# Relative attention: score products over the 32 rows of their own head instead of masked 128-row products

## The chip, the cores and the metric

The kernel runs on all 8 cores of one Trainium2 chip. Every core computes the first layer for all 8 sequences, each in an order of its own, and from the middle of the network on only its own sequence. The metric is the device time of the slowest core in microseconds, the median of several runs. A profile is taken of one further execution; its trace here is that of core 6, the slowest.

## What is computed

The model is a chain of four attention and four feed-forward layers, with a layer norm after each. The change touches the first attention alone, a relative attention over 16 heads of dimension 8 with 512 positions:

```python
q, k, val = heads(x @ Wq + bq), heads(x @ Wk + bk), heads(x @ Wv + bv)
pos = (_sinusoid_pos_emb(S, D) @ Wp + bp).reshape(S, H, P).transpose(1, 0, 2)
content_score = jnp.einsum('bhsp,bhtp->bhst', q + u, k)
pos_score = _relative_shift(jnp.einsum('bhsp,htp->bhst', q + v, pos))
weights = jax.nn.softmax((content_score + pos_score) / jnp.sqrt(jnp.float32(P)), axis=-1)
out = jnp.einsum('bhst,bhtp->bhsp', weights, val).transpose(0, 2, 1, 3).reshape(B, S, D) @ Wo + bo
```

All else stays as it is: the feed-forward layers, a softmax over the batch, a mixture of experts, a linear attention, six windowed layers and a gated retention layer.

## The kernel before, in words

`relative_attention` works through 128 heads (8 sequences of 16), each in four steps of 128 queries by 512 keys. The 16 heads of a sequence lie in 4 groups of 4 members. Of each group there is one tile of 128 rows: 32 rows to a member, that is 4 pieces of 8 dimensions, where the pieces are high and low halves in 16-bit floats, so that the 16-bit product comes out with the precision of 32 bits. `qu` and `qv` are the queries with the two biases, `kk` the keys, one tile to a group of heads.

Because a tile holds four heads, a product over its 128 rows would mix them. So the kernel before masks one operand. In the set-up, VectorE makes 16 position tables `pos`, one to a head, with the rows of the other three members zero (L807 to L811). During the work GpSimd makes a masked copy `own_k` of the keys for every head (`mask`, L875 to L880), in a ring of three tiles (`OWNS`), three heads ahead. The products then contract over all 128 rows.

For a head g and a step t these instructions follow one another:

- TensorE, `position` (L918, L919): two products, 128(t+1) and 640 - 128(t+1) columns, into `p_ps`, of which there is one only. They wait until the copy of the step before is done.
- ScalarE, `keep` (L1026): copies the 640 columns to `pc`, and after four steps `write` (L1032) sends the head (1280 KB) to a scratch in HBM on ScalarE's queue. SyncE reads it back on its own queue with a slanted pattern (`read`, L901, 1024 KB), which is the relative shift. Three `pc` tiles, five scratches and three `rel` tiles are in use in turns.
- TensorE, `content` (L929): one product of 512 columns into one of two `c_ps` tiles.
- VectorE, `score` (L1061): adds content and `rel` and takes the row's minimum; ScalarE, `exps` (L1019): the exponential.
- TensorE, `turn` (L937): four transposes of 128x128 in 32-bit floats, which VectorE copies out (`turned`, L1068).
- TensorE, `values` (L949): when the four heads of a group are done, four products of 32 output columns each, side by side in the array (128*32 in the profile), in every step of the next head; each is two instructions, eight to a step. So one head in four carries values products.

The order on TensorE is written out by hand (L973 to L985). In every step of round i: `content` of the next heads, `position` of head i+5, `turn` of head i (two steps late), `values` if the round carries them, and in the third step the round's shared jobs: projections of queries and keys for the next sequence (L958, L960, two instructions of 512 columns each), the values projection, the sums (L966) and the output projection (L970, eight instructions), all in 32-bit floats over the full array. ScalarE and VectorE have such lists too. Position products run five heads ahead of content, so the write and the read of a head have about three rounds' time.

GpSimd's list (L882 to L893) has for each round the mask of head i+3 and then the round's splits: `split` (L864, L873) makes the 16-bit pieces of `qu`, `qv` and `kk` from what ScalarE takes out of the projections (L993). The `k` split of the next sequence waits on `own_k_ready`, so that the old keys are no longer needed. `content` waits on `own_k_ready` (L926).

Of the kernel before, what the change touches and what calls it, by code (L numbers as in the profile page):

```python
# [7 lines left out]
F16 = mybir.dt.float16  # L8
ALU = mybir.AluOpType
ACT = mybir.ActivationFunctionType  # L10
AX = mybir.AxisListType
ts, ds = bass.ts, bass.ds
# [3 lines left out]
P = 128  # L16
B, S = 8, 512
# [4 lines left out]
H = 16  # L22
# [689 lines left out]
KEPT = 3  # L712
WIN = S + P
EXS = 3
OWNS = 3

LAG = 2
COPY_LAG = 3
# [32 lines left out]
def relative_attention(nc, m, tag, a, scratch):  # L751
# [5 lines left out]
    with nc.cleanup_on_exit():  # L757
# [4 lines left out]
        bo = sb("bo", [P, 1])  # L762
        bqu, bqv = sb("bqu", [P, GROUPS]), sb("bqv", [P, GROUPS])
        bqu_sum, bqv_sum = sb("bqu_sum", [P, GROUPS]), sb("bqv_sum", [P, GROUPS])
        pos = [sb(f"pos{h}", [P, S + 2], F16) for h in range(H)]
        lo_of_q, lo_of_k = marks[:, 0:1], marks[:, 1:2]
        bk = lambda j: cols[:, 3, j:j + 1]
        with nc.cleanup_on_exit():
            wp, feat = sb("wp", [P, GROUPS, P]), sb("feat", [P, S])
            full = [sb(f"pos_full{j}", [P, S]) for j in range(GROUPS)]  # L770
            high, split = ([sb(f"pos_{n}{j}", [P, S], F16) for j in range(GROUPS)] for n in ("high", "split"))
            pos_ps = [ps(f"pos{j}", [P, S]) for j in range(GROUPS)]
            loaded, bias_sum, bias_ready, pos_made, full_ready, high_ready, split_ready = (
                sem(n) for n in ("loaded", "bias_sum", "bias_ready", "pos_made", "full_ready", "high_ready", "split_ready"))
# [2 lines left out]
            with nc.Block() as block:  # L777
# [11 lines left out]
                @block.vector  # L789
                def _(dve):  # L790
                    dve.wait_ge(loaded, 16 * len(consts))
                    nc.vector.tensor_tensor(bqu_sum[:], cols[:, 0, :], cols[:, 1, :], ALU.add).then_inc(bias_sum, 1)
                    nc.vector.tensor_tensor(bqv_sum[:], cols[:, 0, :], cols[:, 2, :], ALU.add).then_inc(bias_sum, 1)
                    dve.wait_ge(bias_sum, 2)
                    nc.vector.tensor_scalar(bqu[:], bqu_sum[:], -inv_scale, None, ALU.mult).then_inc(bias_ready, 1)
                    nc.vector.tensor_scalar(bqv[:], bqv_sum[:], -inv_scale, None, ALU.mult).then_inc(bias_ready, 1)
                    for j in range(GROUPS):
                        dve.wait_ge(pos_made, j + 1)
                        nc.vector.tensor_scalar(full[j][:], pos_ps[j][:], cols[:, 4, j:j + 1], None, ALU.add).then_inc(full_ready, 1)
                    for j in range(GROUPS):  # L800
                        dve.wait_ge(full_ready, j + 1)
                        nc.vector.tensor_copy(high[j][:], full[j][:]).then_inc(high_ready, 1)
                    for j in range(GROUPS):
                        dve.wait_ge(high_ready, j + 1)
                        nc.vector.scalar_tensor_tensor(out=split[j][:], in0=high[j][:], scalar=lo_of_k, in1=full[j][:],
                                                       op0=ALU.mult, op1=ALU.add).then_inc(split_ready, 1)
                    for h in range(H):  # L807
                        nc.vector.memset(pos[h][:, 0:2], 0.0)
                        dve.wait_ge(split_ready, h // MEMBERS + 1)
                        nc.vector.tensor_scalar(pos[h][:, 2:], split[h // MEMBERS][:], marks[:, 2 + h % MEMBERS:3 + h % MEMBERS],  # L810
                                                None, ALU.mult)  # L811
                    dve.wait_ge(bias_ready, 2)

        qu, kk = ([sb(f"{n}{j}", [P, S], F16) for j in range(GROUPS)] for n in ("qu", "kk"))
        qv = [sb(f"qv{j}", [P, S + 2], F16) for j in range(GROUPS)]
        full, high = [sb(f"x{u}", [P, S]) for u in range(2)], [sb(f"high{u}", [P, S], F16) for u in range(2)]
        own_k = [sb(f"own_k{u}", [P, S], F16) for u in range(OWNS)]
        vals = [sb(f"vals{u}", [P, TB, (H + 1) * VC]) for u in range(2)]
        pc = [sb(f"pc{u}", [P, TB, WIN]) for u in range(KEPT)]
        rel = [sb(f"rel{u}", [P, TB, S]) for u in range(RINGS)]  # L820
# [7 lines left out]
        p_ps = ps("pps", [P, 2 * S])  # L828
        c_ps, t_ps = ([ps(f"{n}ps{u}", [P, S]) for u in range(2)] for n in ("c", "t"))
        o_ps, m_ps = ps("o", [P, S]), ps("m", [P, S])  # L830
        names = ("zeroed", "made", "used", "full_ready2", "high_ready2", "split_ready2", "vals_ready", "own_k_ready", "p_ready",
                 "pc_ready", "c_ready", "s_ready", "ex_ready", "t_ready", "et_ready", "pv_ready", "osb_ready", "ln_ready",
                 "rec_ready", "on_ready", "x_ready")
        zeroed, made, used, full_ready, high_ready, split_ready, vals_ready, own_k_ready, p_ready, \
            pc_ready, c_ready, s_ready, ex_ready, t_ready, et_ready, pv_ready, osb_ready, ln_ready, \
            rec_ready, on_ready, x_ready = (sem(n) for n in names)
        out_done = [sem(f"out_done{u}") for u in range(AHEAD)]
# [7 lines left out]
        with nc.Block() as block:  # L845
            @block.gpsimd
            def _(pool):
# [8 lines left out]
                def split(operand):  # L856
# [9 lines left out]
                    if b >= 1:  # L866

                        g = (b - 1) * H + MEMBERS * (j + 1)
                        if kind == "k":
                            pool.wait_ge(own_k_ready, g)  # L870
                        else:
                            pool.wait_ge(c_ready if kind == "qu" else p_ready, TB * g)
                    nc.gpsimd.tensor_tensor(dst[j][:, 0:S], full[n % 2][:], high[n % 2][:], ALU.add).then_inc(split_ready, 1)  # L873

                def mask(g):  # L875
                    b, j, c = head_of(g)
                    pool.wait_ge(split_ready, operand_at["k", b, j] + 1)
                    if g >= OWNS:
                        pool.wait_ge(c_ready, TB * (g - OWNS + 1))
                    nc.gpsimd.tensor_scalar(own_k[g % OWNS][:], kk[j][:], marks[:, 2 + c:3 + c], None, ALU.mult).then_inc(own_k_ready, 1)  # L880

                for i in range(first, last + 1):  # L882
                    if i >= 0 and i + OWNS < HEADS:
                        mask(i + OWNS)
                    for job in steps.get(i, ()):
                        if job[0] == "q":
                            split(("qu", *job[1:]))
                            split(("qv", *job[1:]))
                        elif job[0] == "k":
                            split(job)  # L890
                    if i == first:
                        for g in range(OWNS):
                            mask(g)  # L893

            @block.sync
            def _(sp):
# [12 lines left out]
            @block.tensor  # L909
            def _(pe):  # L910
                def position(g, t):
                    b, j, _ = head_of(g)
                    if t == 0:
                        pe.wait_ge(split_ready, operand_at["qv", b, j] + 1)
                    if TB * g + t >= 1:
                        pe.wait_ge(pc_ready, TB * g + t)
                    own = P * (t + 1)
                    nc.tensor.matmul(p_ps[:, S - own:S], qv[j][:, t * P:(t + 1) * P], pos[g % H][:, 2 + S - own:2 + S], start=True, stop=True)  # L918
                    nc.tensor.matmul(p_ps[:, S:S + WIN - own], qv[j][:, t * P + 1:(t + 1) * P + 1], pos[g % H][:, 1:1 + WIN - own],  # L919
                                     start=True, stop=True).then_inc(p_ready, 1)  # L920

                def content(g, t):
                    b, j, _ = head_of(g)
                    if t == 0:
                        pe.wait_ge(split_ready, operand_at["qu", b, j] + 1)
                        pe.wait_ge(own_k_ready, g + 1)  # L926
                    if TB * g + t >= 2:
                        pe.wait_ge(s_ready, TB * g + t - 1)
                    nc.tensor.matmul(c_ps[t % 2][:], qu[j][:, ts(t, P)], own_k[g % OWNS][:], start=True, stop=True).then_inc(c_ready, 1)  # L929

                def turn(g, k):
                    if k == 0:
# [1410 lines left out]
```

## Time and profile before

| | |
|---|---|
| Median of 3 runs (lowest, highest) | 2871.56 us (2862.41, 2886.21) |
| The profiled execution's own time | 2846.84 us |
| Its span, core 6 (all cores 2810.8 to 2844.8) | 2844.8 us |
| Mean granted TensorE clock on core 6, as a share of 2.4 GHz | 0.915 |
| Busy: TensorE, VectorE, ScalarE, GpSimd | 76%, 67%, 62%, 45% of the span |
| Moved by DMA | 377.42 MB, mean 133 GB/s |

The page's rows give an instruction's line, engine and operation, output and inputs by the program's names, shapes, a count, the busy time and the mean duration of one, and the engine's idle time before them with what ended it. "128*128" is the part of TensorE's array that a product uses, rows by columns. Matmuls are pipelined: their recorded durations overlap, and what one holds of the array is read from the distance of the starts. The profiled execution is 0.9% under the median of the runs.

### The profile page before, as it was taken

The numbers are of one execution on the slowest core, as the hardware profiler recorded it, in microseconds if no ns is written. First come the engines' busy times: TensorE is split into PE (matmuls) and PEld (weight loads), VectorE is DVE, ScalarE is ACT, GpSimd is POOL, SyncE is SP. The second block draws the span as 40 slices with busy tenths as digits, with TensorE's granted clock in tenths as the row PEclk, the third lists the DMA queues.
The fourth block names the chain that finished last, engine by engine and source line by source line (L and its number), as shares of the span: only waits on it lengthen the run. The fifth ranks groups of instructions, "written<-read, shape, count | busy, mean of one in ns | idle before, by whom it ended". The sixth has DMA issues, their size and how long they took to land. (4 is left out here: it accounts for less than half of the span.)

```text
span 2844.8 us, 49660 instructions; the slowest of 8 cores (2810.8 to 2844.8 us)
## 1 busy us (share of the span) xinstructions
PE 2172.9 (76%) x17282; PEld 1261.9 (44%) x17330; DVE 1911.2 (67%) x3203; ACT 1752.4 (62%) x3536; POOL 1288.7 (45%) x837
## 2 busy tenths in 40 slices
PE   3688888788888887577777777695878888798855
PEld 1244444344444442344444444373655555465532
DVE  1377676667767674299999999324856758576641
ACT  1678777778878765466666666333756656565512
POOL 3344544445454413288888888101423425233220
PEclk7799999999999998799999999796989989899966
DMA  1899999999999980111111100202222222223100
GB/s 54 270 311 318 313 297 303 301 292 320 325 310 314 314 273 3 24 25 13 28 13 28 13 13 2 63 10 83 58 78 71 68 65 71 70 51 88 31 6 19
DMA packets 191108, 377.42 MB, mean 133 GB/s; under 512 B 19718, under 2 KB 38028, under 8 KB 188940
## 3 DMA queue, kind: packets, MB, share of 16 engines
q1 hardware_dynamic: 123276, 206.46, 26.9%
q10 hardware_dynamic: 67584, 167.78, 17.5%
q8 instruction: 140, 2.29, 0.3%
q14 instruction: 108, 0.88, 0.1%
HBM read 161.84 MB, written 168.03 MB: 116 GB/s over the span
## 5 line engine op out<-in xcount | busy, mean ns | idle before, releaser
L673 POOL TENSOR_TENSOR l1a_prob<-l1a_ex,l1a_rec 128x1024 f32<-128x1024 f32 x256 | 514.8, 2011 | 105.0 <-ACT l1a_rec L641 105.0
L1061 DVE CUSTOM_DVE_ANT_0 l0a_s<-l0a_cps_psum,l0a_rel 128x512 f32<-128x512 f32 x512 | 350.3, 684 | 293.0 <-PE l0a_cps_psum L929 184.7
L1026 ACT ACTIVATE l0a_pc<-l0a_pps_psum 128x640 f32<-128x640 f32 x512 | 358.0, 699 | 154.1 <-PE l0a_pps_psum L919 153.8
L1019 ACT ACTIVATE l0a_ex<-l0a_s,l0a_ntop 128x512 f32<-128x512 f32 x512 | 365.6, 714 | 73.6 <-DVE l0a_ntop L1061 70.8
L1068 DVE COPY l0a_et<-l0a_tps_psum 128x512 f32<-128x512 f32 x512 | 352.8, 690 | 44.2 <-PE l0a_tps_psum L937 41.8
L633 ACT ACTIVATE l1a_ex<-l1a_s_psum 128x1024 f32<-128x1024 f32 x256 | 262.2, 1025 | 194.9 <-PE l1a_s_psum L567 194.6
L604 DVE TENSOR_REDUCE l1a_top<-l1a_s_psum 128x128 bf16<-128x1024 f32 x256 | 310.9, 1215 | 26.1 <-PE l1a_s_psum L560 26.1
L937 PE MATMUL l0a_tps_psum<-model_ident,l0a_ex 128*128 128x128 f32 x2048 | 317.3, 279 | 3.7 <-DVE l0a_et L1068 3.0
L611 DVE TENSOR_REDUCE l1a_total<-l1a_ex 128x128 f32<-128x1024 f32 x256 | 309.5, 1209 | 2.4 <-ACT l1a_ex L633 2.4
L864 POOL TENSOR_SCALAR l0a_high<-l0a_x,l0a_marks 128x512 f16<-128x512 f32 x96 | 150.0, 1563 | 336.4 <-ACT l0a_x L993 336.4
L880 POOL TENSOR_SCALAR l0a_own_k<-l0a_kk,l0a_marks 128x512 f16<-128x512 f16 x128 | 199.4, 1563 | 200.9 <-PE l0a_cps_psum L929 200.9
L567 PE MATMUL l1a_s_psum<-l1a_top,l1a_minus 128*128 128x512 bf16 x512 | 156.6, 388 | 160.5 <-DVE l1a_top L604 160.5
L918 PE MATMUL l0a_pps_psum<-l0a_pos,l0a_qv 128*128 128x128 f16 (+3 forms) x512 | 162.3, 317 | 142.4 <-ACT l0a_pc L1026 125.6
L937 PEld LDWEIGHTS l0a_tps_psum<-model_ident,l0a_ex 128*128 128x128 f32 x2048 | 248.8, 144 | 47.7 <-DVE l0a_et L1068 6.6
L1930 ACT ACTIVATE l2fa_ex<-l2fa_s_psum,l2fa_ntop,l2fa_scq 128x128 f32<-128x128 f32 x384 | 170.3, 455 | 123.0 <-DVE l2fa_ntop L2018 123.0
L1964 POOL TENSOR_TENSOR l2fa_ksum<-l2fa_cos_partk,l2fa_sin_partk 128x512 f32<-128x512 f32 x48 | 65.4, 1364 | 387.9 <-DVE l2fa_sin_partk L1993 309.3
L929 PE MATMUL l0a_cps_psum<-l0a_own_k,l0a_qu 128*128 128x512 f16 x512 | 201.3, 393 | 33.1 <-DVE l0a_ntop L1061 33.0
L918 PEld LDWEIGHTS l0a_pps_psum<-l0a_pos,l0a_qv 128*128 128x128 f16 x512 | 49.9, 98 | 307.8 <-ACT l0a_pc L1026 233.7
L560 PE MATMUL l1a_s_psum<-l1a_own_q,l1a_kk 128*128 128x128 f16 x2048 | 158.2, 221 | 25.7 <-DMA l1a_own_q<-l1a_q_lo 25.5
L560 PEld LDWEIGHTS l1a_s_psum<-l1a_own_q,l1a_kk 128*128 128x128 f16 x2048 | 137.7, 99 | 87.0 <-issue 26.7
L582 PE MATMUL l1a_o_psum<-l1a_prob,l1a_own_v 128*32 128x128 f32 x4096 | 166.6, 281 | 3.2 <-POOL l1a_prob L673 3.2
L919 PE MATMUL l0a_pps_psum<-l0a_pos,l0a_qv 128*128 128x512 f16 (+3 forms) x512 | 160.8, 314 | 0.0
(340 smaller groups left out, 4213.5 us busy)
## 6 DMA issues: line engine op xcount, KB each, us to landing
scratch<-l0a_pc ACTq DMA_DIRECT2D x128, 1280.0 KB, 9.9
l0a_rel<-scratch SPq DMA_DIRECT2D x128, 1024.0 KB, 9.5
l2fa_swappedk<-l2fa_rawk SPq DMA_DIRECT2D x192, 64.0 KB, 2.0
l2fa_swappedq<-l2fa_rawq SPq DMA_DIRECT2D x192, 64.0 KB, 2.0
l2f_wqkv<-in_L_ffn_Wqkv SPq DMA_DIRECT2D x6, 1536.0 KB
l2f_vev<-l2fa_v SPq DMA_DIRECT2D x48, 128.0 KB, 2.3
l1f_w<-in_L_ffn_w SPq DMA_DIRECT2D x16, 256.0 KB, 6.0
l2f_wo<-in_L_ffn_Wo SPq DMA_DIRECT2D x6, 512.0 KB
```

Of the source, the lines that this page charges most:

```text
L560: last = nc.tensor.matmul(s_ps[n % SLOTS][:, b, :], kk[g % 2][:, ts(b * TB + k, P)], own_q[c][:, ts(b * TB + q, P)], start=(b % HALF == 0) ...
L604: nc.vector.tensor_reduce(top[n % SLOTS][:], s_ps[n % SLOTS][:].rearrange("p b q -> p q b"), AX.X, ALU.max).then_inc(top_ready, 1)
L611: nc.vector.tensor_reduce(total[n % EXS][:], ex[n % EXS][:], AX.X, ALU.add).then_inc(total_ready, 1)
L633: nc.scalar.activation(ex[n % EXS][:], s_ps[n % SLOTS][:].rearrange("p b q -> p q b"), ACT.Exp, scale=inv_scale).then_inc(ex_ready, 1)
L673: nc.gpsimd.tensor_tensor(prob[n % PROBS][:].rearrange("p b q -> p q b"), ex[n % EXS][:], rec[n % EXS][:].rearrange("p (q b) -> p q b", b= ...
L918: nc.tensor.matmul(p_ps[:, S - own:S], qv[j][:, t * P:(t + 1) * P], pos[g % H][:, 2 + S - own:2 + S], start=True, stop=True)
L929: nc.tensor.matmul(c_ps[t % 2][:], qu[j][:, ts(t, P)], own_k[g % OWNS][:], start=True, stop=True).then_inc(c_ready, 1)
L937: done = nc.tensor.transpose(t_ps[k % 2][:, ts(t, P)], ex[g % EXS][t][:, ts(k, P)], m.ident[:])
L1019: nc.scalar.activation(ex[g % EXS][t][:], s[t][:], ACT.Exp, scale=-1.0, bias=ntop[:, g % 2, t:t + 1]).then_inc(ex_ready, 1)
L1026: nc.scalar.activation(pc[g % KEPT][:, t, :], p_ps[:, first_col:first_col + WIN], ACT.Copy).then_inc(pc_ready, 1)
L1061: nc.vector.tensor_tensor_reduce(s[t][:], c_ps[t % 2][:], rel[g % RINGS][:, t, :], 1.0, 3.0e38, ALU.add, ALU.min, ntop[:, g % 2, t:t + 1]) ...
L1068: nc.vector.tensor_copy(et[g % MEMBERS][k][:], t_ps[k % 2][:]).then_inc(et_ready, 1)
```

## The change

`position` and `content` now slice both operands to the 32 rows of the head's own member, `of = slice(32c, 32c + 32)`, so that the product runs in a row tile of the array, 32 rows by 128 columns, at the member's place. The masks go: `own_k`, its ring, its semaphore and GpSimd's 128 instructions. The 16 position tables become 4, one to a group, and the split writes straight into them: 16 table instructions of VectorE go, and of 16 short memsets 4 stay. `content` waits for the split of the keys instead of the mask, and the `k` split of the next sequence waits on the content products of the old keys. Columns, waits on `pc_ready` and `s_ready`, and the order on every engine stay.

```diff
-        pos = [sb(f"pos{h}", [P, S + 2], F16) for h in range(H)]
+        pos = [sb(f"pos{j}", [P, S + 2], F16) for j in range(GROUPS)]
...
                     for j in range(GROUPS):
+                        nc.vector.memset(pos[j][:, 0:2], 0.0)
                         dve.wait_ge(high_ready, j + 1)
-                        nc.vector.scalar_tensor_tensor(out=split[j][:], in0=high[j][:], scalar=lo_of_k, in1=full[j][:],
+                        nc.vector.scalar_tensor_tensor(out=pos[j][:, 2:], in0=high[j][:], scalar=lo_of_k, in1=full[j][:],
                                                        op0=ALU.mult, op1=ALU.add).then_inc(split_ready, 1)
-                    for h in range(H):
-                        nc.vector.memset(pos[h][:, 0:2], 0.0)
-                        dve.wait_ge(split_ready, h // MEMBERS + 1)
-                        nc.vector.tensor_scalar(pos[h][:, 2:], split[h // MEMBERS][:], marks[:, 2 + h % MEMBERS:3 + h % MEMBERS],
-                                                None, ALU.mult)
...
-                        if kind == "k":
-                            pool.wait_ge(own_k_ready, g)
-                        else:
-                            pool.wait_ge(c_ready if kind == "qu" else p_ready, TB * g)
+                        pool.wait_ge(p_ready if kind == "qv" else c_ready, TB * g)
...
-                def mask(g):
-                    b, j, c = head_of(g)
-                    pool.wait_ge(split_ready, operand_at["k", b, j] + 1)
-                    if g >= OWNS:
-                        pool.wait_ge(c_ready, TB * (g - OWNS + 1))
-                    nc.gpsimd.tensor_scalar(own_k[g % OWNS][:], kk[j][:], marks[:, 2 + c:3 + c], None, ALU.mult).then_inc(own_k_ready, 1)
...
-                    if i >= 0 and i + OWNS < HEADS:
-                        mask(i + OWNS)
...
                 def position(g, t):
-                    b, j, _ = head_of(g)
+                    b, j, c = head_of(g)
+                    of = slice(ROWS * c, ROWS * (c + 1))
...
-                    nc.tensor.matmul(p_ps[:, S - own:S], qv[j][:, t * P:(t + 1) * P], pos[g % H][:, 2 + S - own:2 + S], start=True, stop=True)
-                    nc.tensor.matmul(p_ps[:, S:S + WIN - own], qv[j][:, t * P + 1:(t + 1) * P + 1], pos[g % H][:, 1:1 + WIN - own],
+                    nc.tensor.matmul(p_ps[:, S - own:S], qv[j][of, t * P:(t + 1) * P], pos[j][of, 2 + S - own:2 + S], start=True, stop=True)
+                    nc.tensor.matmul(p_ps[:, S:S + WIN - own], qv[j][of, t * P + 1:(t + 1) * P + 1], pos[j][of, 1:1 + WIN - own],
                                      start=True, stop=True).then_inc(p_ready, 1)
 
                 def content(g, t):
-                    b, j, _ = head_of(g)
+                    b, j, c = head_of(g)
+                    of = slice(ROWS * c, ROWS * (c + 1))
                     if t == 0:
-                        pe.wait_ge(split_ready, operand_at["qu", b, j] + 1)
-                        pe.wait_ge(own_k_ready, g + 1)
+                        pe.wait_ge(split_ready, max(operand_at["qu", b, j], operand_at["k", b, j]) + 1)
...
-                    nc.tensor.matmul(c_ps[t % 2][:], qu[j][:, ts(t, P)], own_k[g % OWNS][:], start=True, stop=True).then_inc(c_ready, 1)
+                    nc.tensor.matmul(c_ps[t % 2][:], qu[j][of, ts(t, P)], kk[j][of, :], start=True, stop=True).then_inc(c_ready, 1)
```

## Rows read from the trace of the kernel before

**Rows 1.** The page, part 2: share of the DMA engines in 40 slices of the span

```profile
DMA  1899999999999980111111100202222222223100
```

**Rows 2.** Windows: length, busy PE, PEld, DVE, ACT, POOL; granted clock, DMA share, GB/s

```profile
72.00:97.00 25.00, 12.49 (x36) 2.49 (x35) 1.13 (x3) 12.09 (x18) 10.34 (x8) 0.50 0.59 181
126.00:1040.00 914.00, 760.84 (x4594) 391.45 (x4592) 648.26 (x1484) 707.76 (x1132) 413.21 (x288) 0.97 0.98 311
```

**Rows 3.** The two DMA queues from 100 to 950 us: packets, MB, share

```profile
q10 hardware_dynamic: 59074, 146.67, 51.7%
q1 hardware_dynamic: 58993, 117.16, 46.4%
```

**Rows 4.** Waits from 100 to 950 us: who for whom, us, times, longest

```profile
POOL l0a_own_k L880 <- PE l0a_cps_psum L929: 148.0, 32, 17.3
ACT l0a_pc L1026 <- PE l0a_pps_psum L919: 125.5, 126, 3.0
...
DVE l0a_s L1061 <- DMA l0a_rel<-scratch: 93.8, 37, 6.2
```

**Rows 5.** Timeline of PE (start, us): first content product of heads 20, 28, 86, 87

```profile
247.41 0.38 PE L929 MATMUL l0a_cps_psum<-l0a_own_k,l0a_qu 128*128 128x512 f16 x1
...
302.96 0.38 PE L929 MATMUL l0a_cps_psum<-l0a_own_k,l0a_qu 128*128 128x512 f16 x1
...
756.65 0.38 PE L929 MATMUL l0a_cps_psum<-l0a_own_k,l0a_qu 128*128 128x512 f16 x1
...
763.48 0.38 PE L929 MATMUL l0a_cps_psum<-l0a_own_k,l0a_qu 128*128 128x512 f16 x1
```

**Rows 6.** Line L929 on core 6, then core 3: durations, first and last start

```profile
L929 PE MATMUL l0a_cps_psum<-l0a_own_k,l0a_qu x512: 376/379/634, 94.4 to 1060.2; 128*128 128x512 f16 x171
...
L929 PE MATMUL l0a_cps_psum<-l0a_own_k,l0a_qu x512: 379/379/634, 92.0 to 1031.9; 128*128 128x512 f16 x171
```

**Rows 7.** Timeline of the set-up: first and last L810, GpSimd after it

```profile
33.51 0.34 DVE L810 TENSOR_SCALAR l0a_pos<-l0a_pos_split,l0a_marks 128x512 f16<-128x512 f16 x1
...
37.60 0.35 DVE L810 TENSOR_SCALAR l0a_pos<-l0a_pos_split,l0a_marks 128x512 f16<-128x512 f16 x1
...
38.66 0.17 POOL L850 MEMSET l0a_pc<- 128x4 f32 x3 [38.21 <-POOLq L768]
```

**Rows 8.** Groups by line, 100 to 950 us: count, busy, mean ns, idle before

```profile
L880 POOL TENSOR_SCALAR l0a_own_k<-l0a_kk,l0a_marks 128x512 f16<-128x512 f16 x112 | 174.4, 1563 | 148.0 <-PE l0a_cps_psum L929 148.0
```

**Rows 9.** Groups of PE by shape: 8 against 128 rows of contraction

```profile
L1206 PE MATMUL l1f_first_psum<-l1f_b,l1f_gt 8*128 8x128 f32 x8 | 1.2, 283 | 0.0
...
L1210 PE MATMUL l1f_h_psum<-model_ident,l1f_y 128*128 128x128 f32 x4 | 0.7, 286 | 1.2 <-DVE l1f_y L1264 1.2
```

**Rows 10.** Timeline of PE: a projection, then a step without values products

```profile
746.90 1.02 PE L958 MATMUL l0a_m_psum<-model_xt,l0a_wq 128*128 128x512 f32 x2
747.76 0.38 PE L929 MATMUL l0a_cps_psum<-l0a_own_k,l0a_qu 128*128 128x512 f16 x1
...
748.25 0.60 PE L937 MATMUL l0a_tps_psum<-model_ident,l0a_ex 128*128 128x128 f32 x4
748.69 0.38 PE L929 MATMUL l0a_cps_psum<-l0a_own_k,l0a_qu 128*128 128x512 f16 x1
```

**Rows 11.** Timeline of PE: two steps with values products, then a projection

```profile
504.14 0.60 PE L937 MATMUL l0a_tps_psum<-model_ident,l0a_ex 128*128 128x128 f32 x4
504.67 1.06 PE L949 MATMUL l0a_o_psum<-l0a_et,l0a_vals 128*32 128x512 f32 x8
505.67 0.39 PE L929 MATMUL l0a_cps_psum<-l0a_own_k,l0a_qu 128*128 128x512 f16 x1
...
506.70 1.06 PE L949 MATMUL l0a_o_psum<-l0a_et,l0a_vals 128*32 128x512 f32 x8
507.69 1.13 PE L960 MATMUL l0a_m_psum<-model_xt,l0a_wk 128*128 128x512 f32 x2
508.65 0.38 PE L929 MATMUL l0a_cps_psum<-l0a_own_k,l0a_qu 128*128 128x512 f16 x1
```

More of the change, by code:

```diff
@@ L714 @@
 EXS = 3
-OWNS = 3
 LAG = 2
@@ L770, in relative_attention @@
             full = [sb(f"pos_full{j}", [P, S]) for j in range(GROUPS)]
-            high, split = ([sb(f"pos_{n}{j}", [P, S], F16) for j in range(GROUPS)] for n in ("high", "split"))
+            high = [sb(f"pos_high{j}", [P, S], F16) for j in range(GROUPS)]
             pos_ps = [ps(f"pos{j}", [P, S]) for j in range(GROUPS)]
@@ L816, in relative_attention @@
         full, high = [sb(f"x{u}", [P, S]) for u in range(2)], [sb(f"high{u}", [P, S], F16) for u in range(2)]
-        own_k = [sb(f"own_k{u}", [P, S], F16) for u in range(OWNS)]
         vals = [sb(f"vals{u}", [P, TB, (H + 1) * VC]) for u in range(2)]
@@ L830, in relative_attention @@
         o_ps, m_ps = ps("o", [P, S]), ps("m", [P, S])
-        names = ("zeroed", "made", "used", "full_ready2", "high_ready2", "split_ready2", "vals_ready", "own_k_ready", "p_ready",
+        names = ("zeroed", "made", "used", "full_ready2", "high_ready2", "split_ready2", "vals_ready", "p_ready",
                  "pc_ready", "c_ready", "s_ready", "ex_ready", "t_ready", "et_ready", "pv_ready", "osb_ready", "ln_ready",
                  "rec_ready", "on_ready", "x_ready")
-        zeroed, made, used, full_ready, high_ready, split_ready, vals_ready, own_k_ready, p_ready, \
+        zeroed, made, used, full_ready, high_ready, split_ready, vals_ready, p_ready, \
             pc_ready, c_ready, s_ready, ex_ready, t_ready, et_ready, pv_ready, osb_ready, ln_ready, \
@@ L890, in _ @@
                             split(job)
-                    if i == first:
-                        for g in range(OWNS):
-                            mask(g)
             @block.sync
```

## The prediction

> **What bounds the kernel now.** The changed code runs from about 72 to 1082 us of 2844.8. I read the page's slices first: in the second to fifteenth slice the DMA engines are the fullest row, 0.8 to above 0.9 [rows 1]. The windows view of the steady part, 126 to 1040 us, sharpens it: DMA share 0.98 at 311 GB/s, ScalarE busy 708 and TensorE 761 of 914 us, clock granted 0.97 [rows 2]. By queue it is the scratch write with 51.7% and the read with 46.4% [rows 3]; the change touches neither. So the transfers set most of the pace, and what the engines do matters only where they are later.
>
> How close are they? Heads 20 to 28 ran without a stall by DMA: 302.96 - 247.41 = 55.55 us for 8, 6.94 each [rows 5]. Over the stage core 6 took (1060.2 - 94.4) / 127.75 = 7.56 a head, core 3 with the same program (1031.9 - 92.0) / 127.75 = 7.36 [rows 6]. I take 6.94 as the pace of the engines alone and 7.36 as what DMA can sustain; the rest is jitter between them. 128 x (7.56 - 6.94) = 79 us of the stage is thus owed to DMA. The waits agree: VectorE waited 93.8 us for `rel` in the 850 us from 100 to 950 [rows 4].
>
> **The set-up.** The 16 table instructions end VectorE's list: 33.51 to 37.60 + 0.35 = 37.95, 4.44 us, and GpSimd starts at 38.66 [rows 7]. VectorE is the last there, and everything later hangs on it. The four memsets left fall between the splits before. Gain 4.4 us; if only half of it ended at VectorE, 2.2.
>
> **The masks.** 128 x 1.563 us = 200 us of GpSimd go [rows 8]. Nobody waited for them: they stand three heads ahead, and in the waits GpSimd's mask waits on TensorE (148.0 us), not the other way [rows 4]. Worth 0; at most what a mask delays the splits behind it, 1.56 us in each of the 56 rounds with splits, 87 us, all within rounds of slack. The new waits cost 0 as well: behind the `k` split on GpSimd only later splits are queued, and the content products it waits for are from a round or more before; `content` waits for keys split twelve or more heads earlier. If that slack were gone, one late split costs its 1.56 + 1.16 us, once a group of a sequence.
>
> **The products.** Contraction over 32 rows has no row here. The nearest is contraction over 8 rows, 128 columns: 283 ns against 286 over 128 rows [rows 9]. So the columns set the time, and I price the smaller product as before: 0, with 1% either way of the products' 0.49 us a step, 2.5 us in all.
>
> **The change of tile shape.** This is what the change adds. In a plain step content, position and transposes follow without a gap, 747.76 to 748.69 = 0.93 us; the four transposes hold the array 748.69 - 748.25 = 0.44 [rows 10]. In a step with values products the array goes from 128*128 to 128*32 and back. There the transposes take 504.67 - 504.14 = 0.53, 0.09 more; the values products take 505.67 - 504.67 = 1.00, where two passes of 512 columns without a change take 747.76 - 746.90 = 0.86 [rows 10, 11]. A projection behind them takes 508.65 - 507.69 = 0.96, not 0.86: its 32-bit weights, loaded ahead otherwise, are exposed [rows 11]. So a change costs 0.10 us, and 0.10 more if 32-bit weights follow. The Trainium skill, TensorEngine Tiling (Array Packing), section Key Properties, says that changing the tiling mode, not just the tile, drains TensorE. The rows bear it out for column tiles; that row tiles pay too is the Trainium skill's word. Without it the sum below is -4.4 us.
>
> After the change each plain step changes shape twice: after position (32-bit transposes follow, 0.20) and before content (0.11): 0.31 us. A step with values has three changes instead of two: + 0.20. Per 16 heads: 12 heads x 4 x 0.31 + 4 heads x (4 x 0.20 + 0.11 behind the projection) = 14.9 + 3.6 = 18.5 us, 148 us of TensorE in the stage. Against it: in a head's last step content and position belong to members next to each other, other rows of the array, and could run side by side, 0.2 x 128 = 26 us less. Bounds for the term: -26 and +148 us.
>
> What of it is on the path? A head with values (86) took 756.65 - 747.76 = 8.89 us; its TensorE work is 0.93 + 3 x 2.03 + 0.96 = 7.98, nearly all. Here I count it fully, 0.95 x 32 = 30 us. The eight rounds with the output projection (eight instructions, 3.4 us) are TensorE's too: 1.24 x 8 = 10. The next head took 763.48 - 756.65 = 6.83 [rows 5], and TensorE's work in it is 2.03 + 3 x 0.93 + 0.86 = 5.7. The other 88 heads have such slack of a microsecond or more, so ScalarE's and VectorE's work hides their 1.24; with that cover gone, 88 x 1.24 = 109 us. The engines' pace rises by 40 us / 128 = 0.31, to 7.25 a head.
>
> That is still under DMA's 7.36. So DMA takes the difference back: the engines come later, and the read they waited for is there. As jitter remains, I let a fifth through: 8 us, where all would be 40. In the tail behind the last read nothing hides: one values head and a few steps, 1.5 us.
>
> **Sum.** -4.4 + 0 + 0 + 8 + 1.5 = +5 us on the execution's own 2846.84 us (span 2844.8), so 2852, + 0.2%. The median of the runs is 0.9% higher; scaled to it, 2877 us. Within 1%, 29 us, is about what a measurement of this kernel cannot tell from no change.
>
> **Rivals.** *TensorE takes the stage over.* If a change of shape costs twice the values' price, or the slack of the 88 heads is not there when needed, the engines' pace goes over 7.36 and then over the 7.56 of now: all 40 us, and from the point 7.56 every further one, count. For it: TensorE is busy 83% of the steady part [rows 2], and ScalarE waited 125.5 us for position products, which sit in the new gaps [rows 4]. Against it: 79 us of stall are there to absorb. Time: 40 - 4.4 + 1.5 = +37, with a third of the 109 us + 73; 2909 to 2945, I say 2915.
>
> *Row tiles cost nothing, and overlap.* Then TensorE gets up to 26 us back and all cores come to core 3's pace: 128 x (7.56 - 7.36) = 26 and the set-up's 4.4, at most 30 us; likeliest half: 2858. Against it: a stage that DMA paces gives nothing for a faster TensorE. The Trainium skill, TensorEngine Tiling (Array Packing), section Key Properties, also says that different tiles load and multiply in parallel; the eight values instructions in 1.06 us show it for column tiles.
>
> *The clock falls.* From 72 to 97 us, with position products alone and TensorE half busy, the granted clock was 0.50, 1.2 GHz [rows 2]. If products that use a quarter of the rows let it fall to that level more often, a content product takes up to 634 ns instead of 379 [rows 6], and TensorE's 5.7 us a head becomes 11.4. A fifth of the stage so, 25 heads x (11.4 - 7.56) = 96 us: 2970. Against it: transposes, values and projections stay as they are, and fewer stalls mean fewer drops.
>
> **How the numbers follow.** DMA hides it (forecast) 0.52, own range 2862 to 2893; TensorE takes over 0.20; row tiles free 0.18; clock 0.10. The range 2845 to 2925 leaves out the clock's case, the top of the first rival and the bottom of the second, 2 in 10 together. Faster by over 1% (under 2843): about half of the free case, 0.10. Slower by over 1% (over 2900): the clock's 0.10, most of the first rival and a little of the forecast, 0.28. Within: 0.62.
>
> **What would show it.** The step of L810 gone and GpSimd starting 4.4 us earlier; no L880. Plain steps of 1.24 us where 0.93 stood, transposes starting 0.20 later behind position, content 0.10 later behind transposes. VectorE's wait for `rel` well under 93.8 us, the DMA share still 0.97 or more, clock 0.97, last content product within 15 us of 1060. Wrong if the DMA share drops under 0.95 with `rel` waits near zero (TensorE paces), if plain steps stay at 0.93, or if the clock is under 0.9 in the steady part.

## The result and the profile after

The changed kernel is slower: 2976.61 us median (2944.37 to 3029.11) beside 2878.89 us for the kernel before on the same chip, a ratio of 1.0275 with a 95% interval of 1.0232 to 1.0318. Ratios compare undisturbed executions alone; in the others the cores of one die ran at a lower granted clock than the other die's, which is why a median can lie further off than its ratio, and why some runs below have no ratio and are read on single dies or cores. The forecast was 2877 us in a range of 2845 to 2925.

Where does the extra sit? Averaged over the eight cores (four to a die), the first content product starts at 88.1 us instead of 92.7 and the last at 1147.9 instead of 1051.6: 4.6 us won ahead of the loop over heads, 96.2 us lost by the end of it. The spans grew by 99.1 us on average. So it is the loop alone. The page of the kernel after, slowest core, shows it in two rows of part 2 (40 slices of 73.7 us):

```profile
span 2949.3 us, 49426 instructions; the slowest of 8 cores (2912.5 to 2949.3 us)
...
PEclk7578787978888787879999999887989899899967
DMA  1988899999899994020102010021322222222100
```

The DMA engines are busy 0.4 into the sixteenth slice, in which they were idle in [rows 1], and from the third to the sixteenth slice the granted clock is 0.7 to 0.9. The windows view says the same of the steady part, and of two short stretches in it (length, busy PE, PEld, DVE, ACT, POOL with instruction counts; granted clock, DMA share, GB/s):

```profile
126.00:1040.00 914.00, 868.55 (x4182) 376.87 (x4180) 597.76 (x1348) 654.30 (x1034) 219.81 (x162) 0.82 0.91 282
...
484.00:487.00 3.00, 2.57 (x16) 1.24 (x14) 2.35 (x6) 3.00 (x6) 2.21 (x2) 1.00 0.60 96
...
499.00:507.00 8.00, 8.00 (x24) 3.49 (x23) 4.58 (x10) 4.42 (x7) 0.00 (x0) 0.50 1.02 309
507.60:512.00 4.40, 4.17 (x29) 1.83 (x26) 3.39 (x8) 4.01 (x7) 2.72 (x3) 0.99 0.49 128
```

Against [rows 2] TensorE is busy 869 us instead of 761 of 914, with fewer products done in it; the DMA engines fell from 0.98 to 0.91. The mean clock fell from 0.97 to 0.82, and it is a mix of two levels: 0.50 (1.2 GHz) from 499 to 507 us, where TensorE is busy all 8.00 us, and 0.99 (2.4 GHz) right after. The waits from 100 to 950 us (who for whom: us, times, longest) name the engine that is now late:

```profile
ACT l0a_pc L1006 <- PE l0a_pps_psum L899: 213.9, 194, 6.0
DVE l0a_s L1041 <- PE l0a_cps_psum L909: 156.9, 143, 5.5
PEld l0a_cps_psum L909 <- issue: 144.6, 306, 1.5
DVE l0a_et L1048 <- PE l0a_tps_psum L917: 115.3, 222, 1.4
PEld l0a_tps_psum L917 <- issue: 105.8, 345, 0.5
...
DVE l0a_s L1041 <- DMA l0a_rel<-scratch: 13.0, 7, 4.0
```

VectorE's wait for the slanted read was 93.8 us [rows 4]; now it is 13.0 us in 7 waits, and VectorE and ScalarE wait for TensorE instead. The two queues are level, the write's share down from 51.7% and the read's from 46.4% [rows 3]:

```profile
q1 hardware_dynamic: 54167, 107.58, 45.4%
q10 hardware_dynamic: 53346, 132.42, 45.4%
```

The timeline of the kernel after (start, us, engine, line, what, count) has the set-up and the same piece of work at either clock level. GpSimd's first instruction comes first, then plain steps at 1.2 GHz, then the rise, then plain steps at 2.4 GHz:

```profile
33.27 0.17 POOL L844 MEMSET l0a_pc<- 128x4 f32 x3 [32.82 <-POOLq L767]
...
501.13 0.60 PE L909 MATMUL l0a_cps_psum<-l0a_kk,l0a_qu 32*128 32x512 f16 x1
501.53 0.42 PE L898 MATMUL l0a_pps_psum<-l0a_pos,l0a_qv 32*128 32x256 f16 x1
501.74 0.52 PE L899 MATMUL l0a_pps_psum<-l0a_pos,l0a_qv 32*128 32x384 f16 x1
502.20 1.11 PE L917 MATMUL l0a_tps_psum<-model_ident,l0a_ex 128*128 128x128 f32 x4
503.24 0.60 PE L909 MATMUL l0a_cps_psum<-l0a_kk,l0a_qu 32*128 32x512 f16 x1
...
505.22 1.91 PE L938 MATMUL l0a_m_psum<-model_xt,l0a_wq 128*128 128x512 f32 x2
...
523.41 0.39 PE L909 MATMUL l0a_cps_psum<-l0a_kk,l0a_qu 32*128 32x512 f16 x1
523.41 0.38 PE L898 MATMUL l0a_pps_psum<-l0a_pos,l0a_qv 32*128 32x512 f16 x1
523.64 0.21 PE L899 MATMUL l0a_pps_psum<-l0a_pos,l0a_qv 32*128 32x128 f16 x1
523.78 0.66 PE L917 MATMUL l0a_tps_psum<-model_ident,l0a_ex 128*128 128x128 f32 x4
524.37 0.38 PE L909 MATMUL l0a_cps_psum<-l0a_kk,l0a_qu 32*128 32x512 f16 x1
524.74 0.21 PE L898 MATMUL l0a_pps_psum<-l0a_pos,l0a_qv 32*128 32x128 f16 x1
524.79 0.37 PE L899 MATMUL l0a_pps_psum<-l0a_pos,l0a_qv 32*128 32x512 f16 x1
525.10 0.66 PE L917 MATMUL l0a_tps_psum<-model_ident,l0a_ex 128*128 128x128 f32 x4
525.68 0.38 PE L909 MATMUL l0a_cps_psum<-l0a_kk,l0a_qu 32*128 32x512 f16 x1
```

At 2.4 GHz two steps take 0.96 and 1.31 us from content to content, where 0.93 stood before [rows 10]. At 1.2 GHz the step takes 503.24 - 501.13 = 2.11. Content and position of two neighbouring members do start together (523.41 both), once a head. The fall came after the products with values had ended: the last of them start at 482.59 us, 484 to 487 still has clock 1.00, and 499 to 507 has 0.50. The rise came behind a projection (505.22) and a step ahead of the next values products.

The table below has the mean period from one head's first content product to the next's, over all cores and heads 8 to 123, by the head's member number. "Low clock" is the share of a period that the trace records at the low level, taken for each period and averaged over the periods; below it is called the low share. Values products run in the periods of member 1.

```
member                  0      1      2      3
period before, us     6.39   9.99   6.93   6.83
period after, us      8.27   9.58   7.29   8.18
low clock before      0.03   0.06   0.01   0.01
low clock after       0.64   0.13   0.07   0.35
```

The four periods grew by 1.88 - 0.41 + 0.36 + 1.35 = 3.18 us. Over 32 groups of heads that is 102 us, the whole loss (96.2 + 4.6 = 100.8 us between the first content product and the last). It sits in the two members whose clock fell. In member 0's plain steps the trace has 542 steps wholly at the low level with a median of 2.11 us, and 327 wholly at the high level with a median of 1.31 us, which is also the median of 891 such steps before. So a fallen clock costs 0.80 us of a step's 2.11, a share of 0.38. Long periods have more of the low level, so counted by time it is 0.74 of member 0's periods and 0.38 of member 3's. As an estimate, member 0 then owes 0.74 x 8.27 x 0.38 = 2.3 us to the clock (it grew by 1.88), member 3 0.38 x 8.18 x 0.38 = 1.2 (it grew by 1.35).

### The profile page after: what moved, and what is told of

It reads as the page before. It is cut to its first block and busy times, and to the rows that moved or that the text cites. A ratio compares the mean times of both kernels' runs of the same rounds, so it can differ in the third digit from the quotient of the medians.

```text
span 2949.3 us, 49426 instructions; the slowest of 8 cores (2912.5 to 2949.3 us)
## 1 busy us (share of the span) xinstructions
PE 2396.8 (81%) x17330; PEld 1288.2 (44%) x17330; DVE 1919.9 (65%) x3175; ACT 1763.5 (60%) x3536; POOL 1092.5 (37%) x709
## 5 line engine op out<-in xcount | busy, mean ns | idle before, releaser
L917 PE MATMUL l0a_tps_psum<-model_ident,l0a_ex 128*128 128x128 f32 x2048 | 405.8, 331 | 2.2 <-DVE l0a_et L1048 2.2
L917 PEld LDWEIGHTS l0a_tps_psum<-model_ident,l0a_ex 128*128 128x128 f32 x2048 | 259.2, 163 | 175.3 <-issue 135.1
L909 PE MATMUL l0a_cps_psum<-l0a_kk,l0a_qu 32*128 32x512 f16 x512 | 230.2, 450 | 7.7 <-DVE l0a_ntop L1041 7.7
L898 PE MATMUL l0a_pps_psum<-l0a_pos,l0a_qv 32*128 32x128 f16 (+3 forms) x512 | 182.5, 356 | 65.7 <-ACT l0a_pc L1006 65.4
L899 PE MATMUL l0a_pps_psum<-l0a_pos,l0a_qv 32*128 32x512 f16 (+3 forms) x512 | 178.3, 348 | 0.0
L909 PEld LDWEIGHTS l0a_cps_psum<-l0a_kk,l0a_qu 32*128 32x128 f16 x512 | 47.7, 93 | 256.0 <-issue 184.8
L1954 POOL TENSOR_TENSOR l2f_kt<-l2fa_ksum,l2fa_rn 64x512 f32<-64x512 f32 x96 | 125.0, 1302 | 47.8 <-ACT l2fa_rn L1897 18.6
```

What stands on the lines that cost most here:

```text
L898: nc.tensor.matmul(p_ps[:, S - own:S], qv[j][of, t * P:(t + 1) * P], pos[j][of, 2 + S - own:2 + S], start=True, stop=True)
L909: nc.tensor.matmul(c_ps[t % 2][:], qu[j][of, ts(t, P)], kk[j][of, :], start=True, stop=True).then_inc(c_ready, 1)
L917: done = nc.tensor.transpose(t_ps[k % 2][:, ts(t, P)], ex[g % EXS][t][:, ts(k, P)], m.ident[:])
```

## The experiments

Two theories stood against each other. S: the changes of tile shape lengthen TensorE's steps until it paces the loop, and the clock is a by-product. C: products over 32 rows let the clock fall, and the steps at the low level are the loss. All ratios are to the kernel before, measured on the same chip; clock, DMA share and low shares are from the profiled execution, its slowest core unless said.

**Shape changes without fewer rows.** A useless product over 32 rows and 8 columns is added to the kernel before, ahead of each step's transposes:

```
+ nc.tensor.matmul(t_ps[k % 2][:, 0:8], pos[0][0:ROWS, 2:2 + P], pos[0][0:ROWS, 2:10], start=True, stop=True)
```

> The kernel before, all products over 128 rows, with one added product of 32 rows and 8 columns ahead of the four transposes of every step; its result is overwritten by them. Each step so has the two changes of tile shape of the changed kernel, and the products keep their 128 rows. Theory S (the changes of shape lengthen TensorE's steps, and the lower clock comes from the gaps): time at least 2.5% over before, granted clock in the stage near 0.82. Theory C (products of 32 rows hold the clock less, and the lower clock is what costs; the gaps alone are hidden by DMA): clock 0.95 or more, time within 1% of before.

Measured: 1.0081 (1.0045 to 1.0117). The windows view of 126 to 1040 us:

```profile
126.00:1040.00 914.00, 837.55 (x4965) 400.67 (x4964) 638.96 (x1450) 702.47 (x1110) 409.79 (x286) 0.99 0.98 304
```

TensorE is busy 838 of 914 us, nearly as long as in the kernel after, yet the clock is 0.99, the DMA share 0.98 and the loss 0.0081 x 2876.56 = 23 us, under a third of the whole. That is what C expected. Shape changes cost something, but neither lower the clock nor explain the result.

**Fewer rows without shape changes.** In the kernel before, content and position contract over the first 66 rows of their masked operands. 66 rows are more than a tile of 64 holds, so no row tile is used (the profile has them as 66*128). The other rows are left out, so heads of members 2 and 3 get next to no scores:

```
- qv[j][:, t * P:(t + 1) * P], pos[g % H][:, 2 + S - own:2 + S]
+ qv[j][0:66, t * P:(t + 1) * P], pos[g % H][0:66, 2 + S - own:2 + S]
- qu[j][:, ts(t, P)], own_k[g % OWNS][:]
+ qu[j][0:66, ts(t, P)], own_k[g % OWNS][0:66, :]
```

> The kernel before with content and position products over the rows 0 to 65 only, at partition 0, so that the tile shape stays the full array and no shape changes are added. It leaves out the other rows, so heads of members 2 and 3 get next to no scores. Theory S: time within 1% of before, clock 0.97 in the stage. Theory C: fewer active rows hold the clock less with no change of shape: clock between 0.85 and 0.94, time 0.5 to 2% over before.

Measured: 1.0025 (0.9999 to 1.0051):

```profile
126.00:1040.00 914.00, 779.56 (x4477) 407.12 (x4475) 631.63 (x1443) 693.24 (x1105) 408.04 (x285) 0.92 0.97 302
```

A plain step at the high level still takes 0.93 us at its shortest, so nothing is paid for shape. The clock fell to 0.92 all the same, as C expected, and it fell in the members of the table: low shares 0.21, 0.07, 0.01 and 0.15. The time did not follow: C had put it at 0.5 to 2% over before. VectorE still waits 85.7 us for the read, so the transfers may hide the longer steps; that is argued, not shown.

**64-row tiles.** The masked operands of before, with both products over the 64-row tile in which the head lies:

```
+ of = slice(2 * ROWS * (c // 2), 2 * ROWS * (c // 2 + 1))
+ ... qv[j][of, ...], pos[g % H][of, ...]   and   qu[j][of, ...], own_k[g % OWNS][of, :]
```

> The kernel before with its masked operands, content and position products both over the 64 rows of the head's half of the tile (row tiles of 64): two changes of shape a step as in the changed kernel, twice its rows. Theory C: clock of the steady part between 0.82 and 0.97, 0.87 to 0.94, time 1.010 to 1.022 times before. Theory S: the changed kernel's clock and time, 0.82 and 1.025 or more.

Measured: 1.0121 (1.0072 to 1.0169):

```profile
126.00:1040.00 914.00, 847.32 (x4397) 363.44 (x4395) 620.95 (x1408) 681.89 (x1079) 404.68 (x282) 0.92 0.96 295
```

As many shape changes as in the kernel after, twice the rows, less than half the loss, and both of C's ranges met. The clock of 0.92 is that of 66 rows without shape changes.

**One product alone in row tiles.** The masked tables and keys stay; only position, or only content, contracts over the 32 rows of its head:

```
+ of = slice(ROWS * c, ROWS * (c + 1))
position alone: qv[j][of, ...], pos[g % H][of, ...]
content alone:  qu[j][of, ...], own_k[g % OWNS][of, :]
```

> The kernel before with position products alone in row tiles (masked tables and masked keys stay); content keeps 128 rows. Two changes of shape a step as in the changed kernel. Theory S: as the changed kernel, 2.5 to 3% over before. Theory C: 512 of 1152 product columns keep 128 rows, so the clock lies between, 0.87 to 0.95, and the time is 0.5 to 1.8% over before.

> The kernel before with content products alone in row tiles; position keeps 128 rows. Two changes of shape a step, and a position product instead of a 32-bit transpose follows the second, so some 0.1 us less of exposed weights a step. Theory S: 1.5 to 2.5% over before. Theory C: 640 of 1152 product columns keep 128 rows: clock 0.90 to 0.96, time 0.2 to 1.3% over before.

Measured: position alone 1.0050 (1.0015 to 1.0086), content alone 1.0004 (0.9975 to 1.0034), in this order:

```profile
126.00:1040.00 914.00, 829.43 (x4449) 352.62 (x4448) 631.65 (x1431) 691.07 (x1097) 405.98 (x284) 0.96 0.97 299
126.00:1040.00 914.00, 795.20 (x4459) 377.23 (x4459) 631.63 (x1439) 688.42 (x1101) 407.39 (x284) 0.96 0.98 302
```

The parts add up to half a per cent, the whole is 2.75%. As long as one of the two stays on 128 rows, the clock mostly holds; it held a little better than C had it for position (0.87 to 0.95), and content alone cost less than C's 0.2%. Both of S's ranges are missed by far. TensorE is busy longer with position alone, which would fit 32-bit transposes right behind it that lose the cover of their weight loads; the intervals of the two ratios overlap, so that it costs more is not shown.

**A filler in every step.** Useless columns are added to the kernel after, ahead of the transposes, 256 of them over 128 rows, and in a twin over 32:

```
+ nc.tensor.matmul(t_ps[k % 2][:, 0:256], pos[0][0:P, 2:2 + P], pos[0][0:P, 2:258], start=True, stop=True)
twin: pos[0][0:ROWS, 2:2 + P], pos[0][0:ROWS, 2:258]
```

> The changed kernel with one useless product added ahead of the four transposes of every step: 256 columns over all 128 rows, its result overwritten by the transposes. It adds 0.11 us of TensorE a step at full clock, 55 us in the stage, and no change of tile shape. Theory C (what is missing in the changed kernel is work over 128 rows, so that the clock falls): the granted clock of the steady part rises from 0.82 to 0.90 or more, and the time comes under the changed kernel's, 1.010 to 1.022 times before. Theory S (the clock follows from TensorE's lengthened steps and not the other way): clock 0.80 to 0.85, time 1.030 or more.

> The twin of the filler over 128 rows: the same useless product of 256 columns in the same place, over 32 rows. Theory C: it holds the clock little, 0.78 to 0.86, and costs its columns: 1.030 to 1.045 times before. Theory S: the same time as its twin with 128 rows.

Measured: 1.0254 (1.0125 to 1.0383) with 128 rows, 1.0307 (1.0245 to 1.0369) with 32. The clock of the steady part did as C said, 0.91 and 0.83, but the time with 128 rows missed C's 1.010 to 1.022, and the intervals overlap each other and that of the kernel after. The trace tells more than the ratio. With 128 rows the cores 0, 1, 4 and 5 have a clock of 0.87 to 0.91; on the other four a clock of 0.81, between the two levels, was granted for a third of the loop, which the trace of the kernel after does not have. On the first four the periods by member are 7.56, 9.91, 7.21 and 7.78 us: members 0 and 3 gained 0.71 and 0.40 on the kernel after, member 1, where TensorE is full anyway, paid 0.33 for the useless columns. The four periods add up to 32.46 us instead of 33.32, with 32 rows (all cores) to 33.37. The next filler therefore runs only where the clock is low.

**A filler in the low-clock heads alone.** 512 columns over 128 rows, and a twin over 32, only in the rounds of members 0 and 3:

```
+ if ((TB * g + k + LAG) // TB + 1) % MEMBERS in (0, MEMBERS - 1):
+     nc.tensor.matmul(t_ps[k % 2][:], pos[0][0:P, 2:2 + P], pos[0][0:P, 2:2 + S], start=True, stop=True)
twin: pos[0][0:ROWS, 2:2 + P], pos[0][0:ROWS, 2:2 + S]
```

> The kernel after with a useless product of 512 columns over 128 rows ahead of the transposes, only in the rounds of the two heads of four in which the granted clock was low (no products with values in the round). It adds some 0.22 us to eight of sixteen steps, 0.43 us a head. Theory S (only lengths count): the ratio rises to 1.035 to 1.05. Theory C: the low share of these two heads falls from 0.64 and 0.35 to under 0.35 and 0.20, their periods from 8.27 and 8.18 to under 7.9 us, and the ratio falls to 1.010 to 1.022 though TensorE has more to do.

> The twin of the run with 128 rows: the same useless 512 columns in the same rounds, over 32 rows. Theory S: the same ratio as its twin, 1.035 to 1.05. Theory C: the low shares of the two heads stay within 0.15 of those of the kernel after (0.64 and 0.35), and the ratio is 1.028 to 1.05, over its twin's by at least 0.012.

Measured: 2943.82 us median and 1.0214 (1.0083 to 1.0346) with 128 rows; the twin had 3039.62 us and no ratio, so its expected ratio is not decided. Die 0's median span in the profiled execution, with 128 rows and then with 32 rows (it is 2937.9 us in the kernel after):

```profile
die 0 (median of its cores): 2892.7 us, clock 0.895
```

```profile
die 0 (median of its cores): 2955.6 us, clock 0.867
```

And the windows view of core 0, again 128 rows first:

```profile
126.00:1040.00 914.00, 861.39 (x4633) 385.03 (x4633) 624.88 (x1413) 688.75 (x1083) 228.35 (x168) 0.93 0.94 296
```

```profile
126.00:1040.00 914.00, 873.98 (x4344) 375.37 (x4343) 588.69 (x1325) 646.50 (x1019) 219.81 (x162) 0.84 0.87 278
```

By member, on die 0:

```
member                   0      1      2      3
after, us              8.31   9.65   7.28   8.23
  low clock            0.65   0.14   0.07   0.37
128-row filler, us     7.18   9.70   7.37   7.81
  low clock            0.19   0.08   0.09   0.17
32-row filler, us      8.57  10.08   7.13   8.07
  low clock            0.50   0.19   0.03   0.30
```

The low shares came as C expected in both runs, and with 128 rows the periods too. Eight of sixteen steps got 512 useless columns, and die 0 became 2937.9 - 2892.7 = 45 us faster than in the kernel after. Over all eight cores the four periods add up to 32.22 us instead of 33.32, 35 us in 32 groups. The gain is not one of shorter steps: at either level member 0's steps with the filler are longer than those of the kernel after, 1.35 against 1.31 us at the high level and 2.46 against 2.11 at the low one (medians). There are only far fewer wholly at the low level, on die 0 76 instead of 278 of 464. The twin over 32 rows became 2955.6 - 2937.9 = 18 us slower.

Three reserves belong to this. The metric does not show the gain: the ratio's interval, 1.0083 to 1.0346, includes the kernel after's 1.0275. Over the run's other executions three dies were as fast, 2880.0 to 2890.8 us at clocks of 0.897 to 0.905; the rest took 2925.2 to 2943.2 at 0.861 to 0.871. The spans of die 0 were not measured side by side; the kernel before had medians of 2881.76 us beside the fillers and 2878.89 beside the kernel after, which does not explain a gain. And the 63 us between the twins are not all the clock's: the twin's steps are longer at each level, 1.39 us at the high and 2.54 at the low one, which would fit a 128-row filler that has the transposes' own shape and covers their weight loads. But against the kernel after, theory S had no path to fewer low steps, and it put the filler's run at 1.035 to 1.05.

**Was it TensorE's lead?** The kernel after with one more slanted buffer, and the kernel before with the same:

```
- AHEAD = 5
+ AHEAD = 6
```

> The changed kernel with position products six heads ahead instead of five (AHEAD = 6, six scratches): content and position of a step then always belong to different members, other rows of the array, and can run side by side, up to 0.2 us of TensorE less a step, and the transfers get one round more. If what limits the changed kernel is TensorE's time alone (S): 1.00 to 1.015 times before. If the clock limits it (C): two products side by side are still work of few rows, in less time, so the clock stays at 0.82 or falls: 1.015 to 1.035.

> The kernel before with one more slanted buffer (AHEAD 6 for 5), nothing else. If the wait of VectorE for the slanted read (some 86 to 94 us a core in the kernel before) is a round trip that came too late, one more head of lead takes most of it and the ratio is 0.980 to 0.995, with waits for the read under 40 us. If it is the DMA engines' own pace, as the prediction had it, the waits stay over 60 us and the ratio is 0.997 to 1.003.

Measured: after, 2996.63 us median, with no ratio to be had; its clock is 0.82 as in the kernel after, as C expected, and its low shares are 0.68, 0.15, 0.01 and 0.45, so a different meeting of content and position does not raise the clock. For the time the run is inconclusive. Before, 0.9961 (0.9920 to 1.0001), with 70.7 to 79.5 us of waits for the read on the cores of die 0, where the kernel before has 75.7 to 93.2. The waits stayed, as the DMA engines' own pace would have it; the ratio lies between the two expectations, and a gain is not shown.

**The saving without the clock's price.** The kernel before with content alone from `kk` in row tiles. The masks, their ring of keys and their semaphore go; position keeps its 128 rows and masked tables:

```
- own_k = [sb(f"own_k{u}", [P, S], F16) for u in range(OWNS)]
- def mask(g): ...
- ... qu[j][:, ts(t, P)], own_k[g % OWNS][:] ...
+ ... qu[j][of, ts(t, P)], kk[j][of, :] ...
```

> The kernel before with the content products alone in row tiles, straight from kk: the masked keys, GpSimd's masks, their ring and their semaphore are gone; the position products stay on 128 rows with their 16 masked tables. Theory C (rows held lower the clock): like the run with content alone in row tiles, clock 0.94 to 0.97 and a ratio of 0.997 to 1.005. Theory S (the shape changes): half the extra of the run with shape changes alone, 1.002 to 1.008. If the masks on GpSimd had been worth anything, the ratio is under 0.996.

Measured: 1.0008 (0.9967 to 1.0049), and GpSimd's steady part shows what went:

```profile
126.00:1040.00 914.00, 796.36 (x4509) 379.94 (x4509) 640.49 (x1456) 695.18 (x1112) 228.05 (x168) 0.97 0.97 305
```

GpSimd is busy 228 us instead of 413 [rows 2], and no time is won or lost that the interval of 0.4% would show. Clock and ratio lie in C's ranges; the ratio's interval does not exclude S's.

Side by side, by rows contracted:

```
products over                  shape changes   clock   ratio
128 rows (before)              no              0.97    1
128 rows, 8 columns over 32    yes             0.99    1.0081
66 rows, full shape            no              0.92    1.0025
64 rows                        yes             0.92    1.0121
32 rows, content alone         yes             0.96    1.0004
32 rows, position alone        yes             0.96    1.0050
32 rows, both (after)          yes             0.82    1.0275
```

At 64 rows the loss is nearly the sum of its parts (0.81 + 0.25 = 1.06%, measured 1.21). VectorE's waits for the read, on each run's slowest core, show how much of the transfers' cover is left: 93.8 us before, 82.5 with content alone, 60.7 with position alone, 54.0 with 64 rows, 13.0 in the kernel after. With the last halving the cover is nearly used up, and steps at the low level are paid. Rows count even where they add nothing: in the kernel before 96 of the 128 rows of one operand are the mask's zeros, and its clock is 0.97.

## Why the prediction was wrong

- **Set-up, -4.4 us.** Right: averaged over the cores, the first content product comes 4.6 us earlier and GpSimd starts at 32.9 instead of 36.9 us.
- **Masks, 0.** Right within 0.4%, by the run that removes only them and has content in row tiles: 1.0008.
- **The products priced as before, "0, with 1% either way".** Here is the step that failed. At one clock level the price is right: a content product takes a median of 385 ns in the kernel after (379 in [rows 6]).

```profile
L909 PE MATMUL l0a_cps_psum<-l0a_kk,l0a_qu x512: 384/385/628, 88.5 to 1158.2; 32*128 32x512 f16 x171
```

  But its own row has the other level too, a maximum of 628. [Rows 9], 8 against 128 rows, was read at one level and says nothing on which level is granted. The term was put at 0 with 2.5 us of doubt; what came through it is the loop's whole loss but for the shape changes: 0.31 to 0.36 of the steady part at 1.2 GHz (0.03 to 0.06 before), plain steps of 2.11 instead of 1.31 us there, and the last content product 96.2 us later. The Trainium skill, TensorE: Matmul & The Clock Gate, section "Why this matters for your kernels", says that one product over 32 rows takes as long as one over 128 and that the gain lies in tiles running concurrently; the durations agree at one clock level, and the time of the kernel does not follow from them.
- **Change of shape, plain step 1.24 us.** Near enough, a little too dear: with no gap the step takes 1.18 us at the high level, 0.25 over 0.93 where 0.31 was put.

```profile
483.58 0.39 PE L909 MATMUL l0a_cps_psum<-l0a_kk,l0a_qu 32*128 32x512 f16 x1
...
484.76 0.39 PE L909 MATMUL l0a_cps_psum<-l0a_kk,l0a_qu 32*128 32x512 f16 x1
```

  Steps of 1.24 and 1.31 us occur too, but the kernel before has them as well, so they are no price of the change; 0.96 stands in the step where neighbouring members start together, an overlap that the prediction had kept as a bound. (A head with values was priced 0.95 us; its own terms, 4 x 0.20 + 0.11, give 0.91, 29 us for the 32 heads instead of 30.) The Trainium skill, TensorEngine Tiling (Array Packing), section Key Properties, says that a switch of tiling mode drains TensorE; for row tiles the trace now agrees, with 205 ns from the last transpose to content where 109 stood. TensorE's busy time with shape changes alone, 838 of 914 us, is 77 above [rows 2].
- **"DMA hides all but a fifth", 8 us.** Mis-sized, and then gone. With shape changes alone 23 us came through, of the 40 that were put on the path (with an added product of 8 columns a step, and one change more in a step with values, so a little too much); the reasoning that DMA takes the rest held there (DMA share 0.98, waits for the read 65.0 us). In the kernel after it does not hold at all: the share is 0.91, the waits 13.0 us, as the prediction's own test for "TensorE paces" had it.
- **The rival "the clock falls", 0.10.** This is what happened, and its price was close: a fifth of the loop at 1.2 GHz was to cost 96 us. The trace has 0.31 to 0.36 of the steady part at that level, at 96.2 us: more of it was low, and a low step cost 0.80 us, where the rival's 3.84 us a head make 0.96. That the errors cancel to the same 96 is luck. The argument against it, "transposes, values and projections stay as they are", failed: in the rounds that hold content, position and transposes with few other products, the clock fell. "Fewer stalls mean fewer drops" failed too: 499 to 507 us is busy 8.00 of 8.00 and granted 0.50.
- **TensorE takes the stage over, 2909 to 2945.** Its outcome came, by another cause: the wait that disappears and the engine that paces are as described there, the cost of a shape change is not.

The Trainium skill, TensorE: Matmul & The Clock Gate, section "What's actually happening", says that the clock's level is set by how busy TensorE has recently been. The trace differs where busy is read as time: the kernel after is busy for more of the loop than before (869 against 761 us) at a lower clock. What the runs show is that the rows which the products use count as well. Whether it is rows alone, or something that goes with them, these runs do not settle; the run on 66 rows, with shape and instructions unchanged, and the twins of the filler rule out shape, busy time and columns as the whole cause.

## What to carry to other kernels

A product over a quarter of the rows costs the same time at one clock level, but it may change the level, as here: price a row-tiled product at both levels, and see which of TensorE's other work in the same stretch uses all rows. Here the masked zeros were worth more than the masking work that they cost, because GpSimd had time to spare, and the loop lost more by the lower clock than the masks had cost it. A cover such as "DMA hides it" has a limit: work out the pace at which the covered engine passes it, and what would bring it there.

## What the runs showed that was not expected

- Useless work made a loop faster: 512 columns over 128 rows in half the steps, 35 us over all cores, with the clock of the steady part at 0.93 on core 0 (kernel after: 0.83). In the kernel's ratio the gain is not shown.
- The clock alternates within a group of four heads: in member 0's periods 0.74 of the time is at 1.2 GHz, in member 2's 0.08. A mean of 0.82 hides that.
- Contraction over 66 of 128 rows, at an unchanged shape, brought the clock from 0.97 to 0.92.
- A change between row tiles and the full array took 0.09 to 0.10 us: from the last transpose to content 205 ns instead of 109, from 128 position columns to the first transpose 145 instead of 56, and about 50 ns more behind the first transpose where its 32-bit weights came late.
